# Macaron block on one core: projections cut into pieces beside the first score maxima, rows joined earlier, and the FFN's low weight halves moved off the router's stretch

## The chip, the cores and the metric

One NeuronCore of a Trainium2 chip runs the whole block as one program. The metric is the device time of the execution in microseconds; lower is better. A profile shows the five engines: TensorE (PE, with its weight loads as PEld), VectorE (DVE), ScalarE (ACT), GpSimd (POOL) and SyncE (SP, which here only issues DMAs). Each runs its own instructions in order and waits on semaphores for the others.

## The reference

```python
x = L0_attn_x                                    # (1, 2048, 128), fp32
x = x + 0.5 * ffn(layernorm(x), ...)             # the same weights both times
x = x + attn(layernorm(x), wq, wk, wv, wo_w, wo_b)
x = x + 0.5 * ffn(layernorm(x), ...)

def ffn(h):                                      # 16 experts, all computed, 4 count
    probs = softmax(h @ router_w + router_b)     # (2048, 16)
    topw, topi = top_k(probs, 4);  c = topw / sum(topw) scattered to (2048, 16)
    return sum_e (gelu(h @ w1[e] + b1[e]) @ w2[e] + b2[e]) * c[:, e]   # 128 -> 256 -> 128

def attn(h):                                     # 16 heads of 8, all 2048 x 2048 scores
    Q, K = rope(h @ wq.T), rope(h @ wk.T);  V = h @ wv.T
    return softmax(Q K^T / sqrt(8)) V @ wo_w.T + wo_b
```

## The kernel before

**Three phases.** `ffn_phase` runs, then `attention_phase`, then `ffn_phase` again (`first=False`). x stays in SBUF as 16 tiles of 128 tokens; four tiles make a block of 512 tokens (NB = 4 blocks).

**High and low halves.** To keep fp32 accuracy at fp32r speed, an operand is split: a high half (a cast to fp32r) and a low half (the value less its high half). A product is three fp32r matmuls: high x high, high x low, low x high. Weights w1 and w2 are split once, in the first layer: each comes in four chunks of 1024 columns, (c, m) for chunk c of w1 (m = 0) or w2 (m = 1). Before, ScalarE casts the high halves of chunks 0 to 2 (L300, `split_high`) and GpSimd those of chunk 3 (L277); GpSimd subtracts to get all eight low halves (L281), each as soon as its high half is there.

**Start of an FFN layer.** SyncE loads x and the weights. VectorE takes the statistics of x (L87, L90), the variance (L109) and the inverse deviation (L101 to L105), and normalizes h, tile by tile (L114). TensorE transposes h (L123) into `mid`, ScalarE casts it to hh (L313), VectorE subtracts to hl (L392), TensorE forms the router's logits (L508, L509), ScalarE copies them (L308) and TensorE turns them back (L514). Then VectorE has the router alone (L397 to L426): a reduction, 16 maxima, comparisons with the fourth largest, the exponential's product, the sum, and `c2`, the combine weights. TensorE transposes c2 (L558), ScalarE copies it as c2T (L335, L336), and the loop over 16 experts x 2 halves = 32 units per block starts: `mids` (TensorE, L541), Gelu (ScalarE, L330), gate gc = g x c (VectorE, L441), high half gh (ScalarE, L343), low half gl = gc - gh (VectorE, L452), down projection (TensorE, L586). For the first 10 units of block 0 the spread c comes from a PSUM bank (cb, L548), afterwards by DMA (c_all). TensorE runs `mids` of three units ahead of the router's end.

**Start of the attention.** Queries and keys are stored as four planes of 8 rows per head in DRAM and read back as 32-row groups (tiles qm and kr), four heads to a group g; so a score matmul uses 32 rows, and two heads run side by side (L1055). Each of the 4 blocks of Q and of K is a projection: two fp32 matmuls of 128x512 (L1105), one for each rotation part, into `st`. Three projections are finished by VectorE (`BY_VECTOR`). Five are finished by GpSimd (`BY_GPSIMD`, in the order K2, K3, Q1, Q2, Q3), each through ScalarE's copy (L861), GpSimd's product and sum (L822, L823), ScalarE's high half (L867), GpSimd's low half (L827), and SyncE's stores and loads (L752, L763).

**First maxima.** A group G of scores is 4 heads x 512 queries x 2048 keys. The softmax's maximum comes first: 32 units u, each one pair of score matmuls (L1055, `max_scores`) into one of two banks of `ring`, and one VectorE reduction of 128x1024 (L916). Unit u needs key block u // 8. The list `PROLOGUE` gives 32 units of group 0 and the first 4 of group 1, ahead of the loop. `PROJECT_BESIDE = {1: 1, 7: 2, 12: 3, 17: 4}` says ahead of which unit of group 0 TensorE does GpSimd projection n; `project_values_of(3)`, the values of the last block (L1098), stands ahead of unit 4. Unit 0 of group 1 waits for all of that group's keys. Then VectorE negates the maxima (L920 to L930, into mfull) and zeros `acc` (L1005); `rows_and_queries` (L1063, L1066) joins them with the queries, and ScalarE copies the result back to qm (L834).

**The attention loop.** 16 groups of 16 steps; a step is four score matmuls (L1079), four exponentials (ScalarE, L900), the values (L1089) and two maxima units of the next group (L1055, L916).

## Time and profile before

| what | value |
|---|---|
| median of 3 runs | 1157.6 us (1151.0 to 1159.74) |
| the profiled execution | 1154.13 us |
| its span, first to last instruction | 1152.3 us |
| TensorE busy | 1058.0 us, 92% |
| VectorE busy | 1019.3 us, 88% |
| ScalarE busy | 921.8 us, 80% |
| GpSimd busy | 57.9 us, 5% |

The span is one execution, followed instruction by instruction; the time beside it contains 1.8 us around the span. The shares are averages over three phases, so they say little about a single stretch; for that, windows and the timeline are used. A row of the timeline gives the start, the duration (of all instructions of the row together, where it has xN), the engine, the line, and in brackets how long the engine had been idle and what ended it. The clock that TensorE is granted has two levels, 1.2 and 2.4 GHz; the page shows it in tenths of the higher one, windows as a fraction.

### The profile page before, as it was taken

How to read it: one execution, taken by the hardware profiler on the slowest of the kernel's cores; microseconds unless marked ns; L12 is line 12 of the kernel's file. 1: busy time of each engine (PE TensorE's matmuls, PEld its weight loads, DVE VectorE, ACT ScalarE, POOL GpSimd, SP SyncE). 2: the span in 40 equal slices, each digit the busy share in tenths (PEclk: the TensorE clock that was granted, in tenths of full speed). 3: DMA queues.
4: the chain of work that ended last, by engine and by line, in shares of the span. 5: the costliest groups of instructions: out<-in, count | busy, mean ns of one | idle time of the engine just before them, and what ended most of it. 6: DMA issues, size and time to landing. Idle time of an engine off the chain costs nothing. (4 is left out here: it accounts for less than half of the span.)

```text
span 1152.3 us, 22638 instructions
## 1 busy us (share of the span) xinstructions
PE 1058.0 (92%) x8122; PEld 583.3 (51%) x8122; DVE 1019.3 (88%) x1384; ACT 921.8 (80%) x1653; POOL 57.9 (5%) x41
## 2 busy tenths in 40 slices
PE   2499999976699999999999999999999967999998
PEld 1377877742233443444334434433433436877876
DVE  7799998985889999999999999999996357988987
ACT  3588888851089999999999999999999747888886
POOL 3500000015200000000000000000000000000000
PEclk9799999996579999999999999999999988999999
DMA  7032323365300000000000000000000001322331
GB/s 208 5 92 87 97 88 90 104 220 196 119 1 11 11 2 11 11 11 3 9 11 11 11 1 11 11 11 1 2 2 2 1 1 43 98 96 90 102 98 56
DMA packets 38045, 58.49 MB, mean 51 GB/s; under 512 B 3808, under 2 KB 13152, under 8 KB 37920
## 3 DMA queue, kind: packets, MB, share of 16 engines
q1 hardware_dynamic: 37040, 56.05, 15.6%
q8 instruction: 58, 0.95, 0.3%
q0 software_dynamic: 240, 0.79, 0.2%
q10 hardware_dynamic: 672, 0.42, 0.2%
q14 instruction: 35, 0.29, 0.1%
HBM read 49.64 MB, written 9.70 MB: 51 GB/s over the span
## 5 line engine op out<-in xcount | busy, mean ns | idle before, releaser
L916 DVE TENSOR_REDUCE at_mpart<-at_ring_ps 128x2 f32<-128x1024 f32 x512 | 583.0, 1216 | 23.6 <-PE at_ring_ps L1055 22.0
L900 ACT ACTIVATE stage<-at_st_ps 128x512 f32<-128x512 f32 x1024 | 545.6, 597 | 41.8 <-PE at_st_ps L1079 25.2
L1079 PE MATMUL at_st_ps<-qm,kr 32*128 32x512 f32 x1024 | 325.8, 500 | 1.4 <-ACT qm L834 0.7
L1089 PE MATMUL at_acc_ps<-stage,at_v 128*9 128x256 f32 x4096 | 319.1, 384 | 7.0 <-ACT at_acc_s L839 7.0
L1055 PE MATMUL at_ring_ps<-kr,qm 32*128 32x512 f32 x1024 | 262.7, 515 | 17.3 <-DVE at_mpart L916 15.5
L1079 PEld LDWEIGHTS at_st_ps<-qm,kr 32*128 32x128 f32 x1024 | 159.9, 183 | 213.9 <-ACT stage L900 153.2
L330 ACT ACTIVATE f_g<-f_mid_ps,b 128x512 f32<-128x512 f32 x256 | 176.4, 690 | 58.5 <-PE f_mid_ps L541 58.4
L441 DVE TENSOR_TENSOR f_gc<-f_g,f_c_all 128x512 f32<-128x512 f32 x236 | 163.3, 692 | 30.5 <-ACT f_g L330 15.2
L452 DVE TENSOR_TENSOR f_gl<-f_gc,f_gh 128x512 fp32r<-128x512 f32 x256 | 175.4, 685 | 0.3
L343 ACT CAST f_gh<-f_gc 128x512 fp32r<-128x512 f32 x256 | 156.4, 611 | 1.4 <-DVE f_gc L441 1.4
L1089 PEld LDWEIGHTS at_acc_ps<-stage,at_v 128*9 128x9 f32 x4096 | 61.4, 88 | 134.0 <-issue 71.2
L1055 PEld LDWEIGHTS at_ring_ps<-kr,qm 32*128 32x128 f32 x1024 | 96.8, 188 | 36.3 <-DVE at_mpart L916 27.3
L586 PE MATMUL f_acc_ps<-f_gh,w2h 128*128 128x512 f32 x256 | 102.8, 402 | 1.4 <-DVE f_gl L452 1.3
L541 PE MATMUL f_mid_ps<-f_hh,w1h 128*128 (+1 forms) x256 | 102.5, 400 | 0.0
L541 PE MATMUL f_mid_ps<-f_hl,w1h 128*128 (+1 forms) x256 | 101.6, 397 | 0.0
L586 PE MATMUL f_acc_ps<-f_gl,w2h 128*128 128x512 f32 x256 | 101.6, 397 | 0.0
L586 PE MATMUL f_acc_ps<-f_gh,w2l 128*128 128x512 f32 x256 | 101.4, 396 | 0.0
L541 PE MATMUL f_mid_ps<-f_hh,w1l 128*128 (+1 forms) x256 | 100.7, 393 | 0.0
L586 PEld LDWEIGHTS f_acc_ps<-f_gh,w2h 128*128 128x128 f32 x256 | 48.1, 188 | 17.3 <-DVE f_gl L452 6.2
L541 PEld LDWEIGHTS f_mid_ps<-f_hh,w1l 128*128 128x128 f32 x256 | 48.3, 189 | 11.7
L541 PEld LDWEIGHTS f_mid_ps<-f_hh,w1h 128*128 128x128 f32 x256 | 48.3, 188 | 11.6
L586 PEld LDWEIGHTS f_acc_ps<-f_gh,w2l 128*128 128x128 f32 x256 | 48.0, 188 | 11.8
(142 smaller groups left out, 542.7 us busy)
## 6 DMA issues: line engine op xcount, KB each, us to landing
f_c_all<-c_scratch SPq DMA_DIRECT2D x118, 256.0 KB, 3.1
stage<-in_w SPq DMA_DIRECT2D x8, 512.0 KB, 8.0
kr<-k_scratch SPq DMA_DIRECT2D x16, 256.0 KB, 3.9
qm<-q_scratch SPq DMA_DIRECT2D x16, 256.0 KB, 2.6
stage<-in_rope SPq DMA_DIRECT2D x4, 512.0 KB, 7.9
k_scratch<-stage SPq DMA_DIRECT2D x6, 256.0 KB, 2.5
q_scratch<-at_by_gpsimd_hi SPq DMA_DIRECT2D x6, 256.0 KB, 2.5
x_tok<-in_x SPq DMA_DIRECT2D x4, 256.0 KB, 4.2
```

The costliest lines, as they stand in the source:

```text
L330: nc.scalar.activation(g[:, u % 2, :], mid[:, u % 4, :], ACT.Gelu, bias=b1[:, u % UNITS:u % UNITS + 1]).then_inc(s_gelu, 1)
L343: nc.scalar.copy(gh[:, u % 4, :], gc[:, u % 4, :]).then_inc(s_ghi, 1)
L441: nc.vector.tensor_tensor(gc[:, u % 4, :], g[:, u % 2, :], spread_c, ALU.mult).then_inc(s_gc, 1)
L452: nc.vector.tensor_tensor(gl[:, u % 4, :], gc[:, u % 4, :], f32(gh[:, u % 4, :]), ALU.subtract).then_inc(s_glo, 1)
L541: mm = nc.tensor.matmul(mid[:, u % 4, :], wp[:, w], hp[:, ts], start=(n == 0), stop=(n == 2))
L586: mm = nc.tensor.matmul(acc[:], wp[:, w], gp[:, u % 4, :], start=False, stop=(u == UNITS - 1 and n == 2))
L900: nc.scalar.activation(probs[:, 2 * (T % DEEP) + head // 2, head % 2 * BLK:(head % 2 + 1) * BLK], st_ps[:, n % SCORES, :], ACT.Exp, scale= ...
L916: nc.vector.tensor_reduce(part[:, 2 * pair:2 * pair + 2, t, c], ring[:, bank], AX_X, ALU.max).then_inc(s_red, 1)
L1055: mm = nc.tensor.matmul(ring[:, bank, n, :], qm[g][rows, t * P:(t + 1) * P], kr[rows, g, c * BLK:(c + 1) * BLK], start=True, stop=True)
L1079: nc.tensor.matmul(st_ps[:, n % SCORES, :], kr[rows, g, s * P:(s + 1) * P], qm[g][rows, :], start=True, stop=True).then_inc(s_st, 1)
L1089: mm = nc.tensor.matmul(acc[QUAD * h:QUAD * h + VW, at:at + HALF], v[:, s, g * HG + h, :], probs[:, 2 * ((G * STEPS + s) % DEEP) + h // 2, ...
```

## The change

**First layer.** GpSimd clears c2 first and then does its other memsets. ScalarE loads the one-hot table first. TensorE does 12 fp32 matmuls of 128x512 on c2's zeros, into a bank that nothing reads, before it transposes h. ScalarE still casts chunks (0,0) and (0,1) early and (1,1), (2,0) and (2,1) behind the logits; GpSimd casts (1,0), (3,0) and (3,1). GpSimd subtracts (0,0), (0,1) and (1,0) once all of h is normalized, and (3,0) and (3,1) once c2 is done. The other three low halves are made by TensorE in six pieces of 512 columns: ident x w (fp32) plus (-ident) x high (fp32r) in one PSUM bank, which ScalarE copies out (`residue`, `copy_low`). They stand behind the three `mids` and ahead of c2's transposes. In the router, the difference to the maximum is written to `ct` and comes ahead of the two comparisons, in both layers.

**Attention.** Each of the four GpSimd projections beside the maxima is cut into four matmuls of 256 columns, one behind each of four score pairs; so are the last block's values, in two pieces of two tiles. ScalarE copies raw block 1 ahead of the last values, and it zeros acc. SyncE loads the first queries ahead of the stores of the third VectorE projection. The rows of group 0 are joined behind unit 1 of group 1.

```diff
@@ ffn_phase
+            BEFORE_ROUTING, AFTER_ROUTING = ((0, 0), (0, 1), (1, 0)), ((3, 0), (3, 1))
+            HIGH_BY_ACT, HIGH_BY_POOL = ((0, 0), (0, 1), (1, 1), (2, 0), (2, 1)), ((1, 0), (3, 0), (3, 1))
+            POOL_LOW = BEFORE_ROUTING + AFTER_ROUTING
+            WARM = 12
+            LOW_BY_PE = [(c, m, n) for c, m in ((1, 1), (2, 0), (2, 1)) for n in range(CH // BLK)]
+            LOW_BANKS = (aux[:], mid[:, 3, :], cb[:, 0, :], cb[:, 1, :], aux[:], mid[:, 3, :])
@@ gpsimd
+                pool.wait_ge(s_h, NB)
+                for c, m in BEFORE_ROUTING:
+                    split_low(c, m)
+                pool.wait_ge(s_c2, 1)
+                for c, m in AFTER_ROUTING:
+                    split_low(c, m)
@@ scalar
             act.wait_ge(s_lm, 1)
-            nc.scalar.activation(ex[:], lg[:], ACT.Exp).then_inc(s_ex, 1)
-            if first:
-                split_high(2)
+            nc.scalar.activation(ex[:], ct[:], ACT.Exp).then_inc(s_ex, 1)
+            if first:
+                for n in range(len(LOW_BY_PE)):
+                    copy_low(n)
@@ tensor
+                pe.wait_ge(s_init, 1)
+                zeros = c2[:].rearrange("p t c -> p (t c)")
+                for n in range(WARM):
+                    nc.tensor.matmul(aux[:], zeros[:, 0:P], zeros[:, 0:BLK], start=True, stop=True)
                 pe.wait_ge(s_small, 16 * 5)
...
+            def residue(n):
+                c, m, part = LOW_BY_PE[n]
+                s = slice(c * CH + part * BLK, c * CH + (part + 1) * BLK)
+                src, hi = ((w1f, w1h), (w2f, w2h))[m]
+                pe.wait_ge(s_hi, SMALL_HIGH + HIGH_BY_ACT.index((c, m)) + 1)
+                if n >= 4:
+                    pe.wait_ge(s_wlo_act, n - 3)
+                nc.tensor.matmul(LOW_BANKS[n], ident[:], src[:, s], start=True, stop=False)
+                nc.tensor.matmul(LOW_BANKS[n], negated[:], hi[:, s], start=False, stop=True).then_inc(s_residue, 1)
...
             for u in range(3):
                 mids(0, u)
+            if first:
+                pe.wait_ge(s_ltc, NB)
+                for n in range(len(LOW_BY_PE)):
+                    residue(n)
+                pe.wait_ge(s_wlo_act, len(LOW_BY_PE))
             pe.wait_ge(s_c2, 1)
@@ attention_phase
-    PROJECT_BESIDE = {1: 1, 7: 2, 12: 3, 17: 4}
+    PROJECT_FROM = {0: 1, 6: 2, 12: 3, 18: 4}
+    VALUES_FROM = 4
...
+            copy_raw(1)
             copy_values(3)
-            for n in range(1, len(BY_GPSIMD)):
+            pool_high(1)
+            act.wait_ge(s_ve, NB)
+            nc.scalar.activation(acc[:], rope[0][:, 0, :], ACT.Copy, scale=0.0).then_inc(s_init, 1)
+            for n in range(2, len(BY_GPSIMD)):
...
+            def beside_max(G, u):
+                if G == 0:
+                    for first_u, n in PROJECT_FROM.items():
+                        if u - first_u in range(4):
+                            project_for_gpsimd(n, [u - first_u])
+                            return
+                    if u - VALUES_FROM in range(2):
+                        for t in range(2):
+                            project_values((NB - 1) * TPB + (u - VALUES_FROM) * 2 + t)
...
-                if G == 0 and u in PROJECT_BESIDE:
-                    project_for_gpsimd(PROJECT_BESIDE[u])
-                if (G, u) == (0, TPB):
-                    project_values_of(NB - 1)
                 max_scores(G, G, 0, u, n % RING)
+                if (G, u) == (1, 1):
+                    pe.wait_ge(s_raw, len(BY_GPSIMD))
+                    rows_and_queries(0)
+                elif G == 0:
+                    beside_max(G, u)
             pe.wait_ge(s_init, 3)
-            pe.wait_ge(s_ve, NB)
-            pe.wait_ge(s_raw, len(BY_GPSIMD))
-            rows_and_queries(0)
```

How the instructions stand in a row is shown at three places. First, GpSimd in the first layer, the last six rows of before, from chunk (2,0) on (the four subtractions ahead of them are like the first two; w1l and w2l are low halves, w1h and w2h high ones, `stage` the loaded weights, f_c is c2):

```order
L281 TENSOR_TENSOR w1l<-stage,w1h 128x1024 [waits f1_weights_hi]
L281 TENSOR_TENSOR w2l<-stage,w2h 128x1024 [waits f1_weights_hi]
L277 CAST w1h<-stage 128x1024 [waits f1_w1_3]
L281 TENSOR_TENSOR w1l<-stage,w1h 128x1024 [waits f1_weights_hi_last_chunk]
L277 CAST w2h<-stage 128x1024 [waits f1_w2_3]
L281 TENSOR_TENSOR w2l<-stage,w2h 128x1024 [waits f1_weights_hi_last_chunk]
```

and now (its lines are those of the changed kernel):

```order
L292 TENSOR_TENSOR w1l<-stage,w1h 128x1024 [waits f1_hi_by_act,f1_h_tok]
L292 TENSOR_TENSOR w2l<-stage,w2h 128x1024 [waits f1_hi_by_act]
L290 CAST w1h<-stage 128x1024 [waits f1_w1_1]
L292 TENSOR_TENSOR w1l<-stage,w1h 128x1024 [waits f1_hi_by_pool]
L290 CAST w1h<-stage 128x1024 [waits f1_w1_3,f1_c2]
L292 TENSOR_TENSOR w1l<-stage,w1h 128x1024 [waits f1_hi_by_pool]
L290 CAST w2h<-stage 128x1024 [waits f1_w2_3]
L292 TENSOR_TENSOR w2l<-stage,w2h 128x1024 [waits f1_hi_by_pool]
```

Five subtractions are left of eight; three stand behind the wait for the normalized h, two behind c2.

Second, TensorE at the first maxima of the attention, before (at_ring is the maxima's two banks, at_st holds a projection, at_acc the values):

```order
L1055 MATMUL at_ring_ps<-kr,qm 128x512 [waits at_keys_group0_0,queries_loaded0,at_hT]
L1055 MATMUL at_ring_ps<-kr,qm 128x512
L1105 MATMUL at_st_ps<-hT,wqk 128x512 [waits at_raw_copied]
L1105 MATMUL at_st_ps<-hT,wqk 128x512
L1055 MATMUL at_ring_ps<-kr,qm 128x512 x2
L1055 MATMUL at_ring_ps<-kr,qm 128x512 [waits at_max_reduced]
L1055 MATMUL at_ring_ps<-kr,qm 128x512
L1055 MATMUL at_ring_ps<-kr,qm 128x512 [waits at_max_reduced]
L1055 MATMUL at_ring_ps<-kr,qm 128x512
L1098 MATMUL at_acc_ps<-wv,hT 128x128 [waits at_v_copied,at_max_reduced]
```

and now:

```order
L1110 MATMUL at_ring_ps<-kr,qm 128x512 [waits at_keys_group0_0,queries_loaded0,at_hT]
L1110 MATMUL at_ring_ps<-kr,qm 128x512
L1160 MATMUL at_st_ps<-hT,wqk 128x256 [waits at_raw_copied]
L1110 MATMUL at_ring_ps<-kr,qm 128x512 x2
L1160 MATMUL at_st_ps<-hT,wqk 128x256
L1110 MATMUL at_ring_ps<-kr,qm 128x512 [waits at_max_reduced]
L1110 MATMUL at_ring_ps<-kr,qm 128x512
L1160 MATMUL at_st_ps<-hT,wqk 128x256
L1110 MATMUL at_ring_ps<-kr,qm 128x512 [waits at_max_reduced]
L1110 MATMUL at_ring_ps<-kr,qm 128x512
L1160 MATMUL at_st_ps<-hT,wqk 128x256
L1110 MATMUL at_ring_ps<-kr,qm 128x512 [waits at_max_reduced]
```

Two matmuls of 512 columns in a row became four of 256, each behind another score pair.

Third, TensorE at the end of these maxima, before (from the third unit of group 1; identr and at_mfull are the two parts of the rows):

```order
L1055 MATMUL at_ring_ps<-kr,qm 128x512 [waits at_max_reduced]
L1055 MATMUL at_ring_ps<-kr,qm 128x512
L1055 MATMUL at_ring_ps<-kr,qm 128x512 [waits at_max_reduced]
L1055 MATMUL at_ring_ps<-kr,qm 128x512
L1063 MATMUL at_st_ps<-qm,identr 128x512 [waits at_raw_copied,at_v_copied,at_init]
L1066 MATMUL at_st_ps<-identr,at_mfull 128x128 [waits at_max_chain]
L1066 MATMUL at_st_ps<-identr,at_mfull 128x128 x3
```

and now (from its second unit):

```order
L1110 MATMUL at_ring_ps<-kr,qm 128x512 [waits at_max_reduced]
L1110 MATMUL at_ring_ps<-kr,qm 128x512
L1118 MATMUL at_st_ps<-qm,identr 128x512 [waits at_raw_copied]
L1121 MATMUL at_st_ps<-identr,at_mfull 128x128 [waits at_max_chain]
L1121 MATMUL at_st_ps<-identr,at_mfull 128x128 x3
L1110 MATMUL at_ring_ps<-kr,qm 128x512 [waits at_max_reduced]
L1110 MATMUL at_ring_ps<-kr,qm 128x512
L1110 MATMUL at_ring_ps<-kr,qm 128x512 [waits at_max_reduced]
L1110 MATMUL at_ring_ps<-kr,qm 128x512
L1134 MATMUL at_st_ps<-qm,kr 128x512 [waits at_exp_or_rows,at_init]
```

The rows moved ahead of the last two pairs of the prologue, and the wait for acc's zeros behind them.

## Rows read from the trace of the kernel before

**Rows 1.** The page, part 2: the span in 40 slices of 28.8 us, tenths busy.

```profile
PE   2499999976699999999999999999999967999998
...
DVE  7799998985889999999999999999996357988987
...
PEclk9799999996579999999999999999999988999999
```

**Rows 2.** Windows: length, busy of PE, PEld, DVE, ACT, POOL, clock, DMA.

```profile
260.60:311.50 50.90, 35.70 (x88) 13.34 (x88) 36.77 (x32) 7.62 (x10) 21.21 (x14) 0.60 0.50 171
311.50:318.90 7.40, 4.74 (x18) 2.62 (x18) 5.54 (x9) 1.50 (x2) 0.00 (x0) 0.50 0.00 1
318.90:333.00 14.10, 13.42 (x92) 4.24 (x89) 10.90 (x10) 9.99 (x20) 0.00 (x0) 0.53 0.00 1
333.00:900.00 567.00, 560.02 (x5904) 227.47 (x5897) 546.70 (x544) 527.72 (x996) 0.00 (x0) 1.00 0.02 7
```

**Rows 3.** Timeline of the first layer's start: start us, us, engine, line, instruction [idle before].

```profile
0.74 1.80 POOL L258 MEMSET onehot<- 128x2048 f32 x1 [0.29 <-POOLq L1286]
...
15.07 2.34 POOL L281 TENSOR_TENSOR w1l<-stage,w1h 128x1024 fp32r<-128x1024 f32 x1 [1.30 <-ACT w1h L300]
...
15.21 6.12 DVE L114 TENSOR_SCALAR f_gc<-x_tok,mv,rstd 128x128 f32<-128x128 f32 x8
...
20.45 2.05 PE L123 MATMUL f_mid_ps<-ident,f_gc 128*128 128x128 f32 x8 [20.45 <-DVE f_gc L114]
```

**Rows 4.** The same timeline, the first layer's router.

```profile
30.78 0.69 DVE L397 TENSOR_REDUCE f_lg<-f_acc_ps 128x256 f32<-128x512 f32 x1 [2.62 <-PE f_acc_ps L514]
...
33.54 2.53 POOL L281 TENSOR_TENSOR w2l<-stage,w2h 128x1024 fp32r<-128x1024 f32 x1
...
33.79 2.56 DVE L403 TENSOR_TENSOR f_eq<-f_lg,f_top 128x256 f32<-128x256 f32 x1
...
39.15 1.28 ACT L330 ACT_TABLE_LOAD   x1
...
40.45 1.26 ACT L330 ACTIVATE f_g<-f_mid_ps,b 128x512 f32<-128x512 f32 x2
...
47.17 1.14 DVE L426 TENSOR_TENSOR f_c<-f_c 128x256 fp32r<-128x256 f32 x1
...
51.65 1.29 DVE L441 TENSOR_TENSOR f_gc<-f_g,f_cb_ps 128x512 f32<-128x512 f32 x2 [3.33 <-PE f_cb_ps L548]
```

**Rows 5.** Timeline of the second layer's router, the same instructions.

```profile
938.97 2.14 PE L123 MATMUL f_mid_ps<-ident,f_gc 128*128 128x128 f32 x8 [7.04 <-DVE f_gc L114]
...
949.17 0.69 DVE L397 TENSOR_REDUCE f_lg<-f_acc_ps 128x256 f32<-128x512 f32 x1 [2.45 <-PE f_acc_ps L514]
...
956.77 0.43 DVE L426 TENSOR_TENSOR f_c<-f_c 128x256 fp32r<-128x256 f32 x1
```

**Rows 6.** Timeline of the attention's start.

```profile
243.72 5.15 PE L1105 MATMUL at_st_ps<-hT,wqk 128*128 128x512 f32 x8 [1.73 <-PEq L131]
...
260.03 0.55 PE L1055 MATMUL at_ring_ps<-kr,qm 32*128 32x512 f32 x2 [1.80 <-issue]
...
260.50 3.59 PE L1105 MATMUL at_st_ps<-hT,wqk 128*128 128x512 f32 x4
...
269.41 1.02 ACT L861 COPY stage<-at_st_ps 128x1024 f32<-128x1024 f32 x1
...
274.92 1.26 POOL L827 TENSOR_TENSOR at_by_gpsimd_lo<-stage,at_by_gpsimd_hi 128x512 fp32r<-128x512 f32 x1 [0.73 <-ACT at_by_gpsimd_hi L867]
...
294.42 17.06 DVE L916 TENSOR_REDUCE at_mpart<-at_ring_ps 128x2 f32<-128x1024 f32 x15 [3.47 <-PE at_ring_ps L1055]
...
300.84 2.85 SPq L763 DMA_DIRECT2D kr<-k_scratch  x6
...
319.27 4.04 ACT L900 ACTIVATE stage<-at_st_ps 128x512 f32<-128x512 f32 x8
```

**Rows 7.** The tile kr (keys), 245 to 320 us: its loads' time to landing.

```profile
DMA to landing us min/median/max: 2.5/3.9/4.7
```

More of the change, by code:

```diff
@@ L1101, in project_values, with project @@
                     mm.then_inc(s_vp, 1)
-            def project(which, b, m, bank):
+            def project(which, b, m, bank, at=slice(0, BLK)):
                 w = slice((2 * which + m) * DIM, (2 * which + m + 1) * DIM)
-                return nc.tensor.matmul(st_ps[:, bank, :], wqk[:, w], hT[:, b * BLK:(b + 1) * BLK], start=True, stop=True)
+                return nc.tensor.matmul(st_ps[:, bank, at], wqk[:, w], hT[:, b * BLK + at.start:b * BLK + at.stop],
+                                        start=True, stop=True)
             def project_for_vector(n):
```

103 lines of the change are left out of this document (61 added, 42 removed).

## The prediction

> **What bounds the kernel now.** I read the page's 40 slices first (28.8 us each): TensorE and VectorE are at 9 in most of them, so a gain must come from where both fall [rows 1]. That is slices 0 and 1, slices 8 to 11 (about 240 to 330 us) and the second layer's start (31 to 33); TensorE's clock is below 9 in slices 1, 9 to 11, 32 and 33 alone. The change works in the first two of these. I then cut the span into windows, and read the timeline in each.
>
> *The first maxima of the attention.* From 260.6 to 311.5 us VectorE does the 32 reductions of the first group and is busy 36.77 of 50.90 us: 14.1 us idle [rows 2]. Back to back a reduction takes 17.06 / 15 = 1.14 us [rows 6]. Each projection for GpSimd is one block of 128x512 fp32 matmuls, 3.59 us at 260.50 [rows 6]; the ring has two banks, so VectorE runs dry behind each. From 311.5 to 318.9 it is idle 1.9 us, and from 318.9 to 333, where TensorE is busy 13.42 of 14.10 us at a clock of 0.53, another 3.2 us [rows 2]. Behind that, to 900 us, TensorE and VectorE are busy 99% and 96% at full clock: there every reduction is on the path, and an earlier start is an earlier end.
>
> *The start of the first FFN layer.* The router's VectorE stretch runs from 30.78 to 48.31 us, 17.5 us [rows 4]. The second layer does the same instructions without GpSimd in 957.20 - 949.17 = 8.0 us [rows 5]. So 9.5 us are stalls: a comparison of 128x256 takes 2.56 us while GpSimd subtracts, 33.54 to 36.07 [rows 4]. Ahead of it, eight tiles are normalized in 6.12 us beside GpSimd's 2.34 us subtraction, and the first transpose starts at 20.45 [rows 3]. GpSimd's own work is 5% of the span, but it sits on VectorE's path here. TensorE waits for the router all that time, and once it runs it is at 9 up to slice 7 [rows 1], so this too goes through to the end.
>
> **The change, part by part: first layer.**
> (a) Start. GpSimd's memsets, which stood in the way of the variance, come first, and its first subtraction waits for all four normalized blocks. h of two blocks should then be ready before 15 us: the 6.12 us from 15.21 on stand for 4.6 us beside GpSimd's two subtractions, which are gone from there. But TensorE first does 12 warm-up matmuls on c2's zeros, from the end of one memset, 0.74 + 1.80 = 2.5 us [rows 3]. An fp32 matmul of 512 columns shows as two records. The eight at 243.72 take 5.15 us after a pause, which is four of 0.86 and four of 0.43 us [rows 6]. So 24 records cost 4 x 0.86 + 20 x 0.43 = 12.0 us if the clock rises the same way: the end is 14.6 us. First transpose at 15.0 instead of 20.45: **-5.4 us** (ends: -7, and +2.8 if the clock never rises, 24 x 0.86 = 20.6 us).
> (b) From there to the logits' reduction it is 10.3 us, and 10.2 in the second layer; the eight transposes take 2.05 and 2.14 us, the second in slices where the clock digit is 8, so both largely at the low level [rows 1, 3 to 5]. At full clock they take half; the later blocks partly hide: **-1.4 us** (0 to -2.5).
> (c) Router. GpSimd now does two subtractions, a cast (taken as half of one) and a third subtraction, 3.5 x 2.34 = 8.3 us [rows 3], from the fourth normalized block, some 5 us behind the first transpose (half of the 8.9 us that (b) leaves), so until 13.4 behind it. The logits' reduction (0.69 us) and the maxima (about 1.3) end 8.9 + 2.2 = 11.1 behind it. The first step with two operands then waits 2.3 us, the rest runs free: 2.3 + 8.0 = 10.3 instead of 17.5: **-7.2 us** (-9.5 if GpSimd is done before, -4 if two more steps are caught).
> (d) TensorE forms six pieces of the low halves: an fp32 matmul (two records) and an fp32r one (half a record, as the score pair below), 0.86 + 0.22 = 1.1 us each at full clock, 6.5 us in all, while it waits for the router anyway. ScalarE copies six banks (about 0.6 us each, from 1.02 us for twice the size [rows 6]) behind the exponential, then loads the Gelu table, 1.28 us, and does two Gelus, 1.26 us [rows 4], which used to be done early. They end about 0.5 us later than c2's first bank is ready: **+0.5 us** (0 to +6: at the low clock the residues take 12.9 us and that cover is gone).
> (e) GpSimd's last four instructions (two casts, two subtractions, 7.0 us) start with c2 and run beside the first gates; the subtraction for gl has two SBUF operands, as the comparison had. In before the first gate starts 3.3 us behind c2 [rows 4], so about two gl steps are caught: **+0.7 us** (0 to +4).
> The Trainium skill, "SBUF — State Buffer", section "Who interferes with whom", says that a VectorE instruction with two SBUF inputs contends with GpSimd's reads and that one with at most one SBUF input, outside the two-port modes, does not. The 2.56 us comparison agrees; no row shows the other half, that gates on a PSUM bank go free. By the rule (e) stays near 0.7 us; were every tensor_tensor blocked, it is 4 us. It speaks against moving work beside gl.
> Sum of the first layer: -5.4 - 1.4 - 7.2 + 0.5 + 0.7 = **-12.8 us**. The exponential's input in the second layer comes two steps sooner; VectorE never waited there: 0.
>
> **The change, part by part: attention.**
> (f) Four pieces of 256 columns (0.86 us at the low clock, 0.43 at full) stand behind one score pair each, 16 for the four projections and two more slots for the values. A score pair holds TensorE 0.47 us at most (260.03 to 260.50 [rows 6]); pair and piece are 1.3 us against 1.14 us of VectorE, so TensorE falls behind only where the clock is low, by 0.2 us each. Taken: ten at the start low, 1 us net of the slack. So the 14.1 us of idle become 1: **-13.1 us** (-11 to -14.1).
> (g) The accumulator's zeros move to ScalarE, which is idle: **-0.5 us**.
> (h) The next group's first maxima wait for all its keys. They are loaded after the last GpSimd projection is stored, at 300.84 [rows 6]. From ScalarE's copy at 269.41 to the low half at 276.2 a projection takes 6.8 us [rows 6]. The last copy can start at 286.7; low half 293.5, the fourth load issued at 295.4, landing 3.9 (up to 4.7) us later [rows 7]: about 299.5. VectorE wants the pair at 298.9, and it is 0.8 us long: **+1.6 us** (0 to +6, where the chain keeps its old end). The query load moved ahead of two stores gains at most 0.3 us, counted 0.
> (i) Rows are joined behind the second pair of the next group. Before, the first exponential came at 319.27, 7.8 us behind the last maximum [rows 2, 6]. Now it is about 5 to 6 behind it, beside VectorE's lead of four reductions (4.6 us). The wait of 1.7 us in 311.5 to 318.9 goes, and of the 3.2 us behind it perhaps 0.7, since the loop at low clock starts relatively sooner: **-2.4 us** (0 to -4.5). The rest of those 3.2 us stays: in before the loop ran 13 us before its clock rose.
> Sum of the attention: -13.1 - 0.5 + 1.6 - 2.4 = **-14.4 us**.
>
> **Sum.** -12.8 - 14.4 = -27.2 us. The profiled execution took 1154.13 us (span 1152.3): 1126.9. The median of the three runs is 3.5 us higher; from it the sum is 1130.4. I take 1129.
>
> **Rivals.**
> *R1, low clock under the warm-up and the residues.* Nothing in before shows fp32 matmuls on zeros, and 20.45 to 28 us was low. Then the first transpose comes at 23.2 (+2.8), the residues end 5 us or so behind c2 (+6 for +0.5), (b) gives nothing: the front yields 2.8 - 7.2 + 6 + 0.7 = +2, and the time is about 1144. Against it: dense fp32 work lifted the clock at 243.72 [rows 6].
> *R2, the key chain takes the place of the projections.* If the last low half ends near its old time, the next group's keys hold VectorE and TensorE until about 305: (h) is +6, total -22.8, about 1133. For it: each projection passes ScalarE, GpSimd, ScalarE, GpSimd and DMA. Against: the four of 6.8 us that follow the first fit under 24 reductions (27 us).
> *R3, slower.* The pairs now leave TensorE no dense blocks from 285 us on, and the loop starts with 32-row matmuls at the low clock. Now ten instructions of VectorE lose 3.2 us there in 14.1 us [rows 2], 0.23 us for each us. The 27.2 us are gone if the clock stays low 27.2 / 0.23 = 118 us longer than now; over 1% slower from 170. Against it: a mean of 0.53 in that window says that the loop left the low clock by itself at its end, about 332 [rows 2]. Time if it lasts 200 us longer: 1129 + 46 = 1175.
> *R4, one of the halves doesn't do what it says* (the maxima still run dry, or the router is still stalled): 1140 to 1142.
>
> **How the numbers follow.** Chances: forecast 0.60; R1 0.08; R2 0.20; R3 0.02; R4 0.10. The forecast's own ends: (a) to (i) at their good ends give -33, of which half seems reachable, 1122 from the median, 1120 from the lower runs; its bad side meets R2 at 1133 to 1138. The range of 8 in 10 reaches into R4: 1119 to 1142. About 1% (11.6 us) is what a measurement here can tell from no change. Faster by over 1% means under 1146: all of the forecast, R2, R4 and nearly all of R1: 0.94; same 0.04; slower 0.02.
>
> **What would show it.** (a) TensorE's warm-up ending near 14.6 us and the first transpose at 15. (c) c2 ready near 35 us, with one or two steps stretched. (d) ScalarE's last residue copy ahead of c2. (e) At most two gl steps over 1 us. (f) VectorE idle at most 2 us over the 32 reductions, the last one ending about 14 us less behind the first than now. (h) One idle of 1 to 2 us ahead of the next group's first reduction. (i) The first exponential about 15 us earlier relative to 260. The forecast is wrong if the second layer or the loop from 333 us on changes its length by over 2 us, or if either sum is off by more than 5 us.

## The result, and the profile after

The changed kernel takes **1139.76 us** (median of four executions: 1137.57, 1139.18, 1140.34 and one of 4107.73, which stands apart; without it the median is 1139.18). The kernel before takes 1156.19 (median of four, 1151.0 to 1159.74), so by the medians it is 16.4 us less. The ratio is **0.987, 95% interval 0.9842 to 0.9897**: clear of no change, and a gain of 1.3%. Ratios here and below leave out slow executions, such as the one of 4107.73 us, and are not the quotients of the medians. The profiled execution is the one of 1140.34 us, its span 1138.2 against 1152.3: 14.1 us less. Predicted were 1129 us, 27.2 less, in a range of 1119 to 1142.

The page of the changed kernel, part 2, the span in slices of 28.5 us, beside [rows 1]:

```profile
PE   8899999989799999999999999999999968999998
...
DVE  6699899977899999999999999999994367988987
...
PEclk9899999985599999999999999999999968999999
```

Slices 0 and 1 of TensorE went from 2 and 4 to 8 and 8 (part of this is the warm-up, which computes nothing). VectorE's fell from 7 and 7 to 6 and 6: an instruction that is held up counts as busy for as long as it takes, and fewer are held up now. But slices 9 and 10 have a clock of 5 and 5, where before had 6 and 5, and VectorE is at 7 in slice 9: the maxima have not become dense.

The timeline of the changed kernel in the first layer, against [rows 3 to 5]:

```profile
14.90 1.04 PE L123 MATMUL f_mid_ps<-ident,f_gc 128*128 128x128 f32 x8
...
23.65 0.69 DVE L425 TENSOR_REDUCE f_lg<-f_acc_ps 128x256 f32<-128x512 f32 x1 [2.06 <-PE f_acc_ps L546]
24.37 1.32 DVE L427 MAX8 f_top<-f_lg 128x8 f32<-128x16 f32 x16
...
25.33 2.37 POOL L292 TENSOR_TENSOR w1l<-stage,w1h 128x1024 fp32r<-128x1024 f32 x1
25.73 2.25 DVE L430 TENSOR_TENSOR f_ct<-f_lg,f_top 128x256 f32<-128x256 f32 x1
27.23 1.02 PE L577 MATMUL f_aux_ps<-stage,ident 128*128 128x512 f32 x2
27.90 0.41 DVE L432 TENSOR_TENSOR f_gt<-f_lg,f_top 128x256 f32<-128x256 f32 x1
...
33.09 0.43 DVE L454 TENSOR_TENSOR f_c<-f_c 128x256 fp32r<-128x256 f32 x1
...
33.95 0.59 ACT L325 CAST w2l<-f_mid_ps 128x512 fp32r<-128x512 f32 x1 [0.51 <-PE f_mid_ps L578]
34.55 1.28 ACT L358 ACT_TABLE_LOAD   x1
35.85 1.26 ACT L358 ACTIVATE f_g<-f_mid_ps,b 128x512 f32<-128x512 f32 x2
37.14 0.58 ACT L363 COPY hT<-f_cb_ps 16x512 f32<-16x512 f32 x1
...
39.27 1.29 DVE L469 TENSOR_TENSOR f_gc<-f_g,f_cb_ps 128x512 f32<-128x512 f32 x2 [5.75 <-PE f_cb_ps L597]
40.64 0.69 DVE L480 TENSOR_TENSOR f_gl<-f_gc,f_gh 128x512 fp32r<-128x512 f32 x1
```

The front goes as forecast up to c2: first transpose at 14.90, one router step stretched to 2.25 us beside GpSimd's subtraction, c2 done at 33.52 instead of 48.31. Then VectorE idles 5.75 us before the first gate (3.33 before): the first residue starts only at 27.23, ScalarE finishes its sixth residue copy at 34.54, one microsecond behind c2, and only then loads the Gelu table and does two Gelus; c2's transposed bank is copied at 37.14. The attention's first projection starts at 231.75 instead of 243.69, 11.9 us sooner.

Windows of the changed kernel (length, busy of PE, PEld, DVE, ACT, POOL, clock, DMA), cut at the same places as [rows 2]: the 32 first maxima, the rows, the loop's start, the loop.

```profile
248.75:298.00 49.25, 42.24 (x102) 18.35 (x102) 37.99 (x32) 8.23 (x11) 21.39 (x14) 0.50 0.49 166
298.00:304.00 6.00, 4.77 (x18) 2.86 (x18) 4.78 (x8) 2.38 (x3) 0.00 (x0) 0.50 0.38 146
304.00:316.60 12.60, 12.60 (x79) 3.93 (x79) 9.89 (x10) 8.35 (x17) 0.00 (x0) 0.50 0.00 1
316.60:886.00 569.40, 562.45 (x5925) 228.41 (x5921) 548.41 (x546) 529.37 (x999) 0.00 (x0) 1.00 0.03 7
```

The maxima last 49.25 us, where they lasted 50.90 [rows 2]. The clock is 0.50 in the whole stretch, where before had a mean of 0.60 in it, and VectorE idles 11.3 us of it (49.25 less 37.99). Why is in the timeline of the attention's start, against [rows 6]:

```profile
249.67 0.79 PE L1110 MATMUL at_ring_ps<-kr,qm 32*128 32x512 f32 x2
250.40 1.22 PE L1160 MATMUL at_st_ps<-hT,wqk 128*128 128x256 f32 x2
251.55 0.79 PE L1110 MATMUL at_ring_ps<-kr,qm 32*128 32x512 f32 x2
...
252.39 1.23 DVE L973 TENSOR_REDUCE at_mpart<-at_ring_ps 128x2 f32<-128x1024 f32 x1 [0.65 <-PE at_ring_ps L1110]
...
299.82 6.88 DVE L973 TENSOR_REDUCE at_mpart<-at_ring_ps 128x2 f32<-128x1024 f32 x6 [1.11 <-PE at_ring_ps L1110]
...
303.48 0.60 ACT L957 ACTIVATE stage<-at_st_ps 128x512 f32<-128x512 f32 x1 [0.25 <-PE at_st_ps L1134]
```

From start to start, a pair of score matmuls takes 0.73 us and a piece 1.15 us. A slot (a pair and the piece behind it) is thus 1.88 us, and VectorE waits 0.65 us in each. A weight load of a piece takes 0.31 us on average.

### The profile page after: what moved, and what is told of

Its sections match the earlier page's. It is cut to its first block and busy times, and to the rows that moved or that the text cites. A ratio compares the mean times of both kernels' runs of the same rounds, so it can differ in the third digit from the quotient of the medians.

```text
span 1138.2 us, 22766 instructions
## 1 busy us (share of the span) xinstructions
PE 1085.7 (95%) x8184; PEld 599.5 (53%) x8184; DVE 1005.5 (88%) x1383; ACT 926.3 (81%) x1660; POOL 51.1 (4%) x39
## 5 line engine op out<-in xcount | busy, mean ns | idle before, releaser
L1110 PE MATMUL at_ring_ps<-kr,qm 32*128 32x512 f32 x1024 | 266.4, 520 | 10.0 <-DVE at_mpart L973 5.9
L1110 PEld LDWEIGHTS at_ring_ps<-kr,qm 32*128 32x128 f32 x1024 | 98.5, 190 | 30.9 <-DVE at_mpart L973 16.7
L590 PEld LDWEIGHTS f_mid_ps<-f_hh,w1h 128*128 128x128 f32 x256 | 49.2, 192 | 11.8
L590 PEld LDWEIGHTS f_mid_ps<-f_hl,w1h 128*128 128x128 f32 x256 | 49.2, 192 | 11.6
```

Source lines behind the costliest of these rows:

```text
L590: mm = nc.tensor.matmul(mid[:, u % 4, :], wp[:, w], hp[:, ts], start=(n == 0), stop=(n == 2))
L1110: mm = nc.tensor.matmul(ring[:, bank, n, :], qm[g][rows, t * P:(t + 1) * P], kr[rows, g, c * BLK:(c + 1) * BLK], start=True, stop=True)
```

## The experiments

Each ratio is to the kernel before in the same session, the numbers in brackets its 95% interval. The kernel before had a median of 1156.19 us in the changed kernel's session and of 1152.36 to 1154.41 in the others, so medians of different sessions are not subtracted from each other here. Spans are those of the profiled executions. Kernels whose code is the same up to the first transpose start it between 14.56 and 15.83 us, so spans differ by some 1 us for this alone; where it matters, times are counted from a named event.

**The two halves by themselves.** ffn_only is the changed FFN phase with the attention of before, att_only the reverse; ffn_only puts back the attention's old tables and order:

```diff
-    PROJECT_FROM = {0: 1, 6: 2, 12: 3, 18: 4}
+    PROJECT_BESIDE = {1: 1, 7: 2, 12: 3, 17: 4}
```

ffn_only, expected:

> The changed first layer with the attention of before. In the changed kernel the attention starts at 231.75 instead of 243.69 us, 11.9 us sooner. Theory T (the two halves add, the first layer gives nearly all): span about 1152.3 - 11.9 = 1140.4 us, the maxima stretch unchanged at 50.9 us and 14.1 us of VectorE idle. Rival (the first layer's gain depends on nothing else but part of it is given back at the attention's start, because the clock stands elsewhere): the attention's start sooner by 11.9, the end by less than 9.

Measured: 1142.6 us, 0.9903 (0.9872 to 0.9935), 11.8 us less.

att_only, expected:

> The changed attention with the first layer of before. Theory T (pieces at the low clock give little): attention's start at 243.7 as before, the 32 reductions in 49.2 us instead of 50.9, the end 2 to 3 us sooner than before. Rival (what I forecast): the 32 reductions in 38 us, the end 14 us sooner.

Measured: 1149.49 us, 0.9966 (0.9943 to 0.9988), 4.9 us less. The two sum to 16.7 us of the whole's 16.4: the FFN half gives about what it was forecast to give, and the missing 10 us belong to the attention. Here are the windows of the first maxima, first of ffn_only (blocks of 512 columns), then of att_only (pieces):

```profile
247.85:296.65 48.80, 33.26 (x88) 12.00 (x88) 36.77 (x32) 7.62 (x10) 21.19 (x14) 0.63 0.52 178
```

```profile
258.36:307.50 49.14, 42.14 (x102) 18.27 (x102) 37.98 (x32) 8.22 (x11) 21.47 (x14) 0.50 0.49 166
```

With pieces TensorE is busy 42.1 us at 0.50, with blocks 33.3 us at 0.63, and the stretch takes the same time: the idle is spread out, and paid for with the clock. att_only met its Theory T here (49.2 us expected). ffn_only did not: 50.9 us were expected, and the same attention code as in before took 48.80, with the clock at 0.63 instead of 0.60. So the 1.65 us by which the changed kernel's maxima are shorter than before's are less than one and the same code differs by between two executions. From the first maximum to the end, the changed kernel takes 889.5 us and ffn_only 889.4.

**Is it the clock or the switching?** Two kernels keep the pieces and fill TensorE's idle ahead of the maxima (fill_gap) and also behind the 14 pairs that have no piece (fill_all), with matmuls whose result nobody reads; they add work and leave nothing out.

```diff
+            for n in range(4):
+                filler()
...
+                    filler()
```

A filler is an fp32 matmul of 256 columns into the bank that the next projection overwrites. The second edit stands in fill_all alone.

> The changed kernel, with four more fp32 matmuls of 256 columns (into a bank that is free then) in the 1.7 us in which TensorE waits for the first queries, 246.5 to 248.2 us. Theory C (the pause ahead of the first pair lets the clock fall, and pieces beside pairs would hold it up if it were up): slot of pair and piece under 1.14 us for at least the first 20 us, the 32 reductions in 38 to 42 us, the end 7 to 11 us sooner. Rival D (the clock falls beside pairs and pieces anyway, as the work in them is too thin): high clock for 3 to 4 us, at most 2 us sooner.

> As fill_gap, and one more such filler behind each of the 14 score pairs of group 0 that have no piece. Theory C: high clock through all 32 units, slots at 1.14 us, and the loop starts at the high clock too: 10 to 14 us sooner than the changed kernel. Rival D: low clock as before, so each filler makes a slot of 1.87 us out of 1.14: 14 x 0.7 = 10 us later than the changed kernel.

Measured: fill_gap 1132.79 us, 0.9823 (0.9783 to 0.9863); fill_all 1128.66 us, 0.9785 (0.9741 to 0.9828). The timeline and a window of fill_gap, and behind them the windows and the timeline of fill_all:

```profile
250.50 0.70 PE L1160 MATMUL at_st_ps<-hT,wqk 128*128 128x256 f32 x2
251.13 0.49 PE L1110 MATMUL at_ring_ps<-kr,qm 32*128 32x512 f32 x2
251.55 0.70 PE L1160 MATMUL at_st_ps<-hT,wqk 128*128 128x256 f32 x2
...
249.56 14.80 DVE L973 TENSOR_REDUCE at_mpart<-at_ring_ps 128x2 f32<-128x1024 f32 x13 [3.85 <-PE at_ring_ps L1110]
264.70 1.23 DVE L973 TENSOR_REDUCE at_mpart<-at_ring_ps 128x2 f32<-128x1024 f32 x1 [0.34 <-PE at_ring_ps L1110]
```

```profile
247.00:262.00 15.00, 13.78 (x56) 7.07 (x56) 12.44 (x11) 4.88 (x8) 8.60 (x7) 1.00 0.67 217
```

```profile
249.00:285.30 36.30, 35.11 (x130) 15.56 (x130) 36.29 (x32) 7.98 (x11) 20.78 (x13) 1.00 0.57 194
...
292.00:304.00 12.00, 11.75 (x64) 4.08 (x62) 10.27 (x10) 9.15 (x16) 0.00 (x0) 0.50 0.00 1
```

```profile
249.00 36.29 DVE L973 TENSOR_REDUCE at_mpart<-at_ring_ps 128x2 f32<-128x1024 f32 x32 [3.85 <-PE at_ring_ps L1110]
...
290.16 2.36 DVE L973 TENSOR_REDUCE at_mpart<-at_ring_ps 128x2 f32<-128x1024 f32 x2 [4.17 <-PE at_ring_ps L1110]
```

With the one gap of 1.7 us filled, thirteen reductions run back to back at full clock, a piece takes 0.63 us from start to start (250.50 to 251.13) and a pair 0.42, and the waits return behind the two units without a piece, at 264.7 us. That is less than the 20 us that Theory C expected. With all such units filled too, all 32 reductions run in 36.29 us without any idle, at full clock: 13 us less than in the changed kernel, with *more* work on TensorE. So at full clock the pieces do what the prediction wanted of them, and it is the low clock, not the switching, that keeps them from it. No run fills the idle between the blocks of before, so how much fillers would give there, without any pieces, is open. fill_all's interval lies clear below the changed kernel's; fill_gap's overlaps it, with a span 7.7 us shorter. Of fill_all's 13 us, 11.3 are left in the span: the four fillers put the first maximum 0.8 us later behind the attention's first projection, and the next maxima now wait 4.17 us for their keys. The loop still starts low, against Theory C.

**The pieces' size.** pieces_512 does each projection in two matmuls of 512 columns, each behind every second pair, instead of four of 256:

```diff
-                    mm = project(which, b, m, 1 + m, slice(half * HALF, (half + 1) * HALF))
+                    if half:
+                        mm = project(which, b, m, 1 + m)
```

> The changed kernel with each projection in two pieces of 512 columns behind two score pairs instead of four of 256 behind four. Theory S (at the low clock a slot is the pair, 0.73 us, the piece and 0.29 us of weight load that a switch leaves bare; the clock stays low): slots of 2.74 us, VectorE idle 1.6 us in each of 8, the 32 reductions in 50 to 51 us, about the 49.25 of the changed kernel. Theory C (the density decides the clock): 1.7 of 2.7 us dense lift the clock for part of the stretch, as the blocks of 3.4 us did in before: 44 to 47 us.

Measured: 1131.87 us, 0.9802 (0.9766 to 0.9838); the maxima take 41.6 us. Its timeline and windows:

```profile
251.19 2.08 PE L1160 MATMUL at_st_ps<-hT,wqk 128*128 128x512 f32 x2
253.19 0.79 PE L1110 MATMUL at_ring_ps<-kr,qm 32*128 32x512 f32 x2
```

```profile
252.00:256.00 4.00, 4.00 (x14) 1.92 (x12) 2.68 (x3) 1.01 (x1) 1.61 (x1) 0.63 0.85 304
256.00:262.00 6.00, 5.07 (x18) 1.73 (x16) 6.00 (x6) 2.72 (x4) 3.47 (x4) 1.00 0.55 166
...
274.00:280.00 6.00, 5.19 (x13) 1.65 (x12) 4.18 (x5) 1.63 (x2) 2.64 (x2) 0.50 0.35 131
```

Both expectations missed: this one is better than either. Two things go with it. At low clock 512 columns in one piece take 2.00 us (251.19 to the next pair at 253.19), two pieces of 256 take 2 x 1.15 = 2.30, so the eight wide pieces save 2.4 us. And the clock rose by itself: 0.63 as a mean of 252 to 256 us, 1.00 in the six behind it, 0.50 again later. Why it rose there and in no slot of the changed kernel is not settled by this run. In this run the wider pieces give 7.7 us of span against the changed kernel, without any filler, where fill_all gives 11.3. How much of the 7.7 is due to the width, and how much to a clock that happened to rise, one profiled execution can't say; all four executions (1125.84 to 1133.32 us) are faster than the changed kernel's three.

**The keys of the next group.** fill_keys is fill_all with the loads of blocks 2 and 3 for groups 1 to 3 issued as soon as that projection is stored, not behind the last one:

```diff
-            for b in range(2, NB):
-                for g in range(1, NG):
-                    load_keys(b, g)
+                if n == 1:
+                    for g in range(1, NG):
+                        for b in range(2, NB):
+                            load_keys(b, g)
```

> As fill_all, and SyncE loads the last two key blocks of groups 1 to 3 right behind the second GpSimd key projection, ahead of the query stores. Theory K (with the maxima at full speed the keys are what the next group waits for: VectorE idle 4.2 us ahead of its first reduction in fill_all): that idle falls to 0.8 us or less, the end 3 to 4 us sooner than fill_all. Rival (the rows or the projection chain hold the loop instead, or the earlier loads delay the query stores): the reduction of group 1 sooner, the first exponential not, the end at most 1 us sooner.

Measured: 1126.69 us, 0.9793 (0.9755 to 0.9831), a ratio that does not tell it from fill_all's 0.9785. From the first maximum to the end its profiled execution takes 873.9 us and fill_all's 877.9. Timeline and window of fill_keys:

```profile
285.70 9.13 DVE L974 TENSOR_REDUCE at_mpart<-at_ring_ps 128x2 f32<-128x1024 f32 x8
```

```profile
298.00:304.00 6.00, 6.00 (x68) 2.19 (x72) 5.41 (x6) 5.23 (x10) 0.00 (x0) 1.00 0.01 3
```

The 4.17 us wait is gone, and the clock is at 1.00 from 298 us on, where fill_all has 0.50 up to 304. That is what Theory K expected, but it rests on the traces alone.

**The front: what the copies and the warm-up cost.** (The front is the first layer up to its first gates.) gelu_first lets ScalarE load the Gelu table and do its two Gelus before its six copies; no_warm drops the 12 warm-up matmuls.

```diff
-            if first:
-                for n in range(len(LOW_BY_PE)):
-                    copy_low(n)
...
+            if first:
+                for n in range(len(LOW_BY_PE)):
+                    copy_low(n)
```

```diff
-            WARM = 12
+            WARM = 0
```

> The changed kernel, with ScalarE's Gelu table load and first two Gelus ahead of its six residue copies instead of behind them. Theory G (the table load and the two Gelus behind the last copy are what makes c2's first copy late: 37.14 us, 3.6 us behind c2, against 1.2 us in before): first copy of c2T at 35.7 to 36.2 us, first gate 1.3 us or so sooner, the end 1 to 1.5 us sooner. Rival (the banks' order holds: the fifth residue waits for the first copy, so the copies end later by what the Gelus took): no gain, or up to 1 us later.

> The changed kernel without the 12 warm-up matmuls. Theory W (they lift the clock for transposes, logits and residues): first transpose 1 us sooner (13.9 instead of 14.90), the way to the logits' reduction 10.3 instead of 8.75 us, residues at the low clock 2.15 instead of 1.09 us each for some of the six, c2T later by 0 to 6 us: the end 1 to 6 us later than the changed kernel. Rival (the work from 14 us on lifts the clock by itself in time): within 1 us of it.

Measured: gelu_first 1136.57 us, 0.9842 (0.9809 to 0.9875); no_warm 1135.44 us, 0.9836 (0.9785 to 0.9887). Neither interval lies clear of the changed kernel's. Timelines, gelu_first and then no_warm:

```profile
38.17 1.29 DVE L469 TENSOR_TENSOR f_gc<-f_g,f_cb_ps 128x512 f32<-128x512 f32 x2 [3.73 <-PE f_cb_ps L597]
39.60 2.37 DVE L480 TENSOR_TENSOR f_gl<-f_gc,f_gh 128x512 fp32r<-128x512 f32 x1
...
39.05 2.38 POOL L292 TENSOR_TENSOR w2l<-stage,w2h 128x1024 fp32r<-128x1024 f32 x1
```

```profile
14.08 2.05 PE L123 MATMUL f_mid_ps<-ident,f_gc 128*128 128x128 f32 x8 [14.08 <-DVE f_gc L114]
...
39.47 1.28 DVE L469 TENSOR_TENSOR f_gc<-f_g,f_cb_ps 128x512 f32<-128x512 f32 x2 [6.28 <-PE f_cb_ps L597]
```

In gelu_first VectorE idles 3.73 us behind c2 instead of 5.75. The order is not the only difference, though: from 24 to 26 us, in the `mids` ahead of the residues, the clock was at 1.00 in gelu_first and at 0.50 in the changed kernel. Two other profiled executions tell the two apart, fill_keys (copies ordered as in the changed kernel, clock at 1.00 in the `mids`) and keys_gelu (copies as in gelu_first, clock at 0.50 there):

```profile
38.11 1.28 DVE L469 TENSOR_TENSOR f_gc<-f_g,f_cb_ps 128x512 f32<-128x512 f32 x2 [3.90 <-PE f_cb_ps L597]
39.54 2.19 DVE L480 TENSOR_TENSOR f_gl<-f_gc,f_gh 128x512 fp32r<-128x512 f32 x1
```

```profile
37.18 1.29 DVE L469 TENSOR_TENSOR f_gc<-f_g,f_cb_ps 128x512 f32<-128x512 f32 x2 [3.73 <-PE f_cb_ps L597]
```

The other profiles fit in: with the changed kernel's order and warm-up, fill_gap, fill_all and pieces_512 have the low clock there and 5.70 to 5.75 us, ffn_only has the high one and 3.89; with gelu_first's order all five have 3.73. So the late gate needs both, the changed kernel's order and a low clock in the `mids`. The new order takes the gate to 3.73 us at either clock, a gain of 2.0 us where the clock is low and of 0.2 where it is up. Part of the gain goes at once: when the gate comes early, the first gl step runs beside GpSimd's last subtraction and takes 2.37 us (2.19 in fill_keys) instead of 0.69.

Without the warm-up the transposes take 2.05 instead of 1.04 us, but start 0.8 us sooner, and the logits' reduction (23.86 against 23.65), the gate (39.47 against 39.27) and the end (span 1138.1 against 1138.2) are where they were: between these two executions the warm-up is worth nothing. The times of no_warm fall in two groups, near 1130.5 and 1140.6 us (two executions each), so its median is no argument for more.

**Together.** keys_gelu is fill_keys and gelu_first in one. best adds six fillers around the last pairs and the first rows (its expectation says five); best_again is the same code on another chip; steady adds one filler ahead of each of the four waits for ScalarE's raw copy (its expectation says three).

```diff
-                nc.tensor.matmul(st_ps[:, 0, 0:HALF], wqk[:, 0:DIM], hT[:, 0:HALF], start=True, stop=True)
+                nc.tensor.matmul(st_ps[:, bank, 0:HALF], wqk[:, 0:DIM], hT[:, 0:HALF], start=True, stop=True)
...
+                    filler(2)
...
+                elif u == 0:
+                    filler()
+                else:
+                    filler(2)
+                    filler(2)
```

```diff
                     if n:
+                        filler()
                         pe.wait_ge(s_raw, n)
```

> The fillers in the queries' wait and behind every pair without a piece (as fill_all), keys of blocks 2 and 3 loaded for groups 1 to 3 right behind the second key projection (as fill_keys), and ScalarE's Gelu table and first two Gelus ahead of its six residue copies (as gelu_first). Theory: the two savings lie in different phases and add: gelu_first took the first gate from 5.75 us behind c2 to 3.73, so -1.5 to -2.0 of the span of fill_keys: a ratio of about 0.976 to 0.978. Rival: the layer's gain is lost again before the first maxima, since the queries wait for blocks and transposes and not for the layer: the same as fill_keys, 0.979.

> keys_gelu and five more filler matmuls of 256 columns around the last three maxima of the prologue (groups 1's rows and units). Theory L: the loop starts at the low clock because TensorE idles around the first group's rows and the exponential's table; with fillers there the granted clock is still full when the loop's first scores come, and the loop's first 10 to 14 us at low clock go at full clock: 2 to 4 us less than keys_gelu, a ratio of about 0.974. Rival: TensorE still waits several us for the first exponential (rows, table) whatever stands ahead, so the clock is low again at the loop's start, or the first loop steps are bound by ScalarE's exponentials anyhow: within 0.5 us of keys_gelu; and slower by up to 1.3 us if the fillers stand in front of the first scores.

> The same code as best, on another chip. In best's profiled execution the granted clock fell to 0.50 at 269 us, in the maxima, behind a wait of TensorE of 0.73 us for ScalarE's copy of the raw projection, where the same wait of 0.66 us in fill_keys left the clock at 1.00; its six times ran from 1122.19 to 1140.1 us. Theory M (a marginal clock): the fall is a matter of the single execution, the fillers around the loop's start cost nothing, and this run spreads again over 1121 to 1140 us with its fastest executions at or below keys_gelu's (1122.03). Rival: the five fillers cost 8 us of themselves, and the fastest execution stays above 1126 us.

> best and one more filler of 256 columns ahead of each of the three waits for ScalarE's copy of a raw projection (behind the eleventh reduction and so on): the wait at which best's clock fell is then filled. Theory M: the clock holds through the maxima in nearly all executions, so the times lie close together, 1120 to 1126 us, ratio about 0.974 to 0.977. Rival: the three fillers push TensorE behind VectorE where there was no wait (0.7 us each, up to 2 us) and the spread of best stays as it was.

Measured: keys_gelu 1123.47 us, 0.976 (0.9729 to 0.9792); best 1131.33 us, 0.9786 (0.9744 to 0.9829); best_again 1130.91 us, 0.9797 (0.9748 to 0.9846); steady **1123.46 us, 0.9735 (0.9717 to 0.9753)**. (Theory L, Theory M and their rivals stand in the expectations above.) The six times of best_again are 1122.08, 1122.81, 1124.22, 1137.6, 1138.12 and 1140.01: two groups 15 us apart, of the same code, with a mean granted clock of 0.986 or 0.987 in the shorter three and of 0.963 to 0.972 in the others. Windows of best's profiled execution (1135.11 us), with its row behind the wait in question, and of best_again's (1122.08):

```profile
265.00:270.00 5.00, 4.26 (x17) 1.93 (x16) 4.80 (x6) 1.63 (x2) 2.67 (x2) 1.00 0.70 208
270.00:275.00 5.00, 5.00 (x13) 1.90 (x11) 3.42 (x3) 0.00 (x0) 2.20 (x2) 0.50 1.00 354
```

```profile
268.57 0.70 PE L1161 MATMUL at_st_ps<-hT,wqk 128*128 128x256 f32 x2 [0.73 <-ACT stage L915]
```

```profile
270.00:275.00 5.00, 5.00 (x20) 2.41 (x20) 5.00 (x5) 0.00 (x0) 1.99 (x2) 1.00 0.97 330
...
292.00:298.00 6.00, 5.26 (x52) 2.01 (x52) 5.40 (x6) 5.06 (x10) 0.00 (x0) 1.00 0.00 0
```

Up to some 269 us both run at full clock, past a wait for ScalarE (0.73 us in best, 0.40 in best_again; fill_keys held the clock past 0.66); in one the clock is then at 0.50 and stays there through the maxima, in the other it holds, the loop too is at full clock from its first step, and the span is 1120.0. The rival of best_again (that fillers of themselves cost 8 us) is out. steady fills those waits: none of its five times (1121.91 to 1129.53) lies near 1138, though its profiled execution lost the clock later, in the rows. This is as Theory M had it, but five times are few, and keys_gelu, without these fillers, has only one of six above 1127 (1133.17). That the wait of 0.73 us made the clock fall in best is not shown. Against the kernel before in their own sessions, keys_gelu is 28.9 us faster and steady 30.1, by the medians, where the changed kernel is 16.4: 12 to 14 us more. For a loop that starts at full clock Theory L expected 2 to 4 us less; counted from the last maximum to the end, best_again's profile shows 1.4 us less than keys_gelu's (835.6 against 837.0), and the medians nothing. keys_gelu's own theory, that gelu_first's saving adds to fill_keys' in full, missed: in fill_keys' profile the gate was already early, and from the first transpose to the first gate keys_gelu saves 0.2 us of it.

## Why the prediction came out as it did

The time lies in the range and its sign is right, but the gain is about half of the forecast (14.1 us of span against 27.2). The first layer's sum was 0.9 us off, and the attention's 12 us. By its own words ("the forecast is wrong if ... either sum is off by more than 5 us") the account of the attention failed. What took place there is what rival R4 named, with a chance of 0.10 and no mechanism: the maxima still run dry. That the time lies in the range is luck in so far as the range was drawn out to 1142 to take in R4; the forecast of 1129 with its reasons did not come about.

| term | forecast | measured in the profiled executions |
|---|---|---|
| (a) first transpose | -5.4 | -5.55 (14.90 against 20.45) |
| (b) to the logits' reduction | -1.4 | -1.6 (8.75 behind it against 10.33) |
| (c) router | -7.2 | -7.7 (9.87 against 17.53) |
| (d) residues | +0.5 | +2.4 (gate 5.75 behind c2 against 3.33) |
| (e) beside gl | +0.7 | 0 (gl takes 0.69) |
| between the first gate and the attention's start | none | +0.5 |
| first layer, to the attention's start | -12.8 | -11.9 |
| (f) pieces | -13.1 | -1.65 (49.25 against 50.90) |
| (g) to (i) zeros, keys, rows | -1.3 | -1.5 (19.1 us from the last maximum to the clock's rise against 20.5) |
| attention | -14.4 | -2.2 (-3.1 up to the clock's rise, +0.9 behind it) |
| all | -27.2 | -14.1 in the spans |

*(f), the step that failed.* It priced a slot at 1.3 us at the low clock: a pair "at most 0.47" and a piece 0.86. Measured are 0.73 and 1.15. The 0.47 is a pair at full clock (fill_gap shows 0.42 to 0.43), not "at most". Before had a pair at the low clock, in a window of 0.50 (300 to 311.5 us), busy 0.79 us where the row used for the forecast had 0.55:

```profile
299.10 0.79 PE L1055 MATMUL at_ring_ps<-kr,qm 32*128 32x512 f32 x2 [0.34 <-DVE at_mpart L916]
```

The 0.86 is the matmul alone. Measured is 0.29 us more at the low clock (1.15) and 0.20 more at full (0.63 against 0.43), about as much as a piece's weight load takes there (0.31 and 0.19 us), so the load at each switch from a pair to a piece does not seem to be covered. And the prediction took only ten slots to be low, where all were. At full clock the slot is 1.06 us, under the reduction's 1.14, as (f) needs. fill_all shows it from the other side: with the clock at 1.00 the term comes out at 14.6 us (50.90 - 36.30), even above its forecast.

*(d), mis-sized in this execution.* The forecast did count the Gelu table and the Gelus behind the sixth copy, and let them end 0.5 us late. It took the residues to be dense while TensorE "waits for the router anyway", and had no price for the `mids` ahead of them: with the clock at 0.50 from 24 to 26 us these nine matmuls end only at 27.23, 3.6 us behind the start of the logits' reduction, where they end 2.0 behind it in fill_keys (26.36 less 24.33). The six copies then follow at the residues' pace, 1.09 us each, and all behind them comes later. With the clock up, fill_keys' 3.90 us is 0.6 above before's 3.33, which is the forecast of 0.5.

*(e), untested in the changed kernel, seen in others.* GpSimd ended at 40.47, before the first gl step at 40.64, since the gates were late: (d)'s loss paid for it. In gelu_first and fill_keys, where the gate is early, one gl step takes 2.37 and 2.19 us instead of 0.69: 1.5 to 1.7 us more, twice the forecast of 0.7 for it and far from the 4 us of "every tensor_tensor". The gates read a PSUM bank and stay at 1.29 us for two there, and in the changed kernel too, where GpSimd's subtraction (38.11 to 40.47 us) runs beside most of both.

*(c)* holds to 0.5 us, with the stretched step where it was forecast. Two slips in its working put GpSimd's end too late: 3.5 x 2.34 is 8.2 us and not 8.3, and half of 8.9 us is 4.5 and not 5, which gives 12.7 us behind the first transpose and not 13.4. Measured are 12.8. The Trainium skill, "SBUF — State Buffer", section "Who interferes with whom", says that of VectorE's instructions those with two SBUF inputs contend with GpSimd's reads, and those with at most one, outside the two-port modes, don't. The traces agree in both halves: the step with two SBUF operands takes 2.25 us beside GpSimd's subtraction and 0.41 behind it, the gl step likewise, while the gates on a PSUM bank go free, and the sixteen MAX8 on one operand, most of them beside GpSimd's cast, take 1.32 us in all, 159 ns each, as in the second layer without GpSimd (160 ns).

*(i)* holds: the first exponential comes 5.5 us behind the last maximum (5 to 6). *(h)* comes out near its number, 1.11 us of idle for the keys (forecast 1.6), but by luck: the forecast was for maxima at full speed, and these were late, as the keys were. Where the maxima run at full speed, in fill_all, the idle is 4.17 us, and (h) was too small. R1 fell as it stands: the warm-up ended at 14.9 us at full clock, and all six residues took 1.09 us each at full clock. But the clock did fall between the two, from about 23.5 to 26.9 us, which R1 had not named, and (d)'s loss starts there. R2 fell in the changed kernel, but its key chain came up at once where the maxima became fast, with the 4.17 us in fill_all. R3 fell: the clock rose some 13 us into the loop in both kernels.

## What to carry to other kernels

Work cut into pieces to hide it under another engine must be priced at the clock that the *new* order will get, with the weight load of every switch in it: here small dense work left TensorE at its low level for a whole stretch of 49 us, where a few large blocks had it up for part of it. Try a coarser cut (halves gained 7.7 us of span here), and try filling the waits: matmuls that compute nothing gained 11.3 us here while taking TensorE's time. When work is put on an engine "while it waits anyway", look at what stands ahead of it and behind it, at either clock, and not only at its sum. And before a difference between two traces is put down to an edit, look in other executions whether the clock alone makes it.

## What the runs showed of the hardware

- In the changed kernel TensorE was busy 42.24 of 49.25 us and the granted clock stayed at 0.50 in all of it, and then in 12.60 us of the loop's start without any idle. With a gap of 1.7 us filled ahead, the same slots held 1.00 for 15 us, and with all units filled, 36 us.
- The same code can hold or lose the clock from one execution to the next: best_again at 1122 us (mean clock 0.987) and at 1138 us (0.971). The Trainium skill, "TensorE: Matmul & The Clock Gate", section "Part 1: The HAM clock gate (the "warmup" mystery)", says that the monitor's window is free-running, so that the number of slow matmuls at a kernel's start differs between runs. The times agree with it in that runs of one kernel differ; here, though, best lost the clock in mid-kernel, at 269 us, and the price is some 15 us. That the window's phase is the cause is not shown.
- A pair with 32 rows of weights and a full-array piece of 256 columns take 0.73 and 1.15 us at the low clock, 0.42 and 0.63 at full: 1.7 to 1.8 times, not twice.
- In no_warm, without any warm-up, two logits matmuls start 0.33 us apart from 20.80 us on, as at full clock, where they had been 0.56 apart at 16.66; that is 6.7 us behind its first matmul. The profile's clock column shows 1.00 in all of this stretch; here the lengths of the rows tell the level, and the column does not.
- A VectorE subtraction of 128x512 with two SBUF inputs took 2.37 us beside GpSimd's subtraction of 2.38 us, and 0.69 without it.
